# Where ScalarE makes the high part of the layer norm's output h: behind the exponential, or behind the copy of the transposed probabilities

**Profile.** One profiled execution on the slowest core, in us unless ns is written; L12 is line 12 of the kernel. 1 busy time (PEld: TensorE's weight loads), 2 busy tenths in 40 slices (PEclk: granted clock), 3 DMA queues, 4 the chain that ended last, 5 costly groups with the idle time before them and its releaser, 6 DMA issues.

```text
span 192.3 us, 6819 instructions; the slowest of 8 cores (186.9 to 192.3 us)
## 1 busy us (share of the span) xinstructions
PE 180.3 (94%) x2884; PEld 151.9 (79%) x2884; DVE 137.0 (71%) x280; ACT 127.2 (66%) x238; POOL 69.8 (36%) x117
## 2 busy tenths in 40 slices
PE   6659999989999999999999999999998899999995
PEld 6558889867777787778777787778886789799994
DVE  0350988779747669977776798887749989764752
ACT  3066888978855577877775679777744966866350
POOL 1170169684444404475440063840005360054100
PEclk9956999999999999999999999999999999999999
DMA  5892335040000000000000000000000000000101
GB/s 104 223 301 82 109 57 209 5 114 2 3 3 0 3 3 0 3 0 3 5 3 0 3 2 3 3 3 0 3 0 3 5 3 0 3 3 0 40 20 55
DMA packets 4110, 6.67 MB, mean 35 GB/s; under 512 B 976, under 2 KB 2384, under 8 KB 4080
## 3 DMA queue, kind: packets, MB, share of 16 engines
q1 hardware_dynamic: 3648, 5.97, 11.1%
q10 hardware_dynamic: 432, 0.27, 0.6%
HBM read 5.71 MB, written 0.52 MB: 32 GB/s over the span
## 4 chain that ended last, share of the span: by engine, by line
PE 63%; DVE 11%; POOL 9%; issue 8%; DMA 4%; ACT 3%; ACTq 0%; POOLq 0%
PE proj_ps L662 12%; PE proj_ps L663 9%; PE proj_ps L664 9%; PE scores_ps L728 7%; PE turn_ps L742 4%; PE heads_ps L755 4%; DMA be_col<-in_ln_b 4%; PE heads_ps L812 4%; PE sum_ps L662 4%; PE sum_ps L664 3%; PE sum_ps L663 3%; POOL z L318 3%; POOL h_lo L325 3%; DVE row_max L562 3%; DVE probs L565 2%
## 5 line engine op out<-in xcount | busy, mean ns | idle before, releaser
L562 DVE TENSOR_REDUCE row_max<-scores_ps 128x8 f32<-128x512 f32 x32 | 22.0, 687 | 19.8 <-PE scores_ps L728 19.8
L447 ACT ACTIVATE heads_hi<-heads_ps 128x512 fp32r<-128x512 f32 x32 | 19.2, 600 | 24.4 <-PE heads_ps L755 24.3
L571 DVE TENSOR_REDUCE row_sum<-probs 128x8 f32<-128x512 f32 x32 | 21.9, 683 | 11.6 <-ACT probs L441 10.9
L728 PEld LDWEIGHTS scores_ps<-keys,queries 64*64 64x64 f32 x1024 | 17.9, 134 | 11.7 <-issue 7.1
L575 DVE TENSOR_TENSOR probs<-probs,row_inv 128x512 f32<-128x512 f32 x32 | 23.3, 728 | 1.1
L582 DVE TENSOR_TENSOR heads_lo<-heads_ps,heads_hi 128x512 fp32r<-128x512 f32 x32 | 21.8, 682 | 2.3 <-ACT heads_hi L447 2.3
L307 POOL TENSOR_TENSOR var_eps<-mean_var,eps_sb 128x2 f32<-128x2 f32 (+1 forms) x8 | 1.6, 200 | 60.1 <-DVE mean_var L540 60.1
L441 ACT ACTIVATE probs<-probs 128x512 f32<-128x512 f32 x32 | 20.1, 627 | 5.0 <-DVE probs L565 5.0
L565 DVE TENSOR_TENSOR probs<-scores_ps,row_max 128x512 f32<-128x512 f32 x32 | 22.1, 692 | 1.1
L728 PE MATMUL scores_ps<-keys,queries 64*64 64x64 f32 x1024 | 22.2, 224 | 0.6 <-ACT queries L431 0.6
L431 ACT ACTIVATE queries<-proj_ps 128x512 f32<-128x512 f32 x32 | 19.0, 594 | 5.6 <-PE proj_ps L664 5.5
(11 more groups left out here) (118 smaller groups left out, 418.1 us busy)
## 6 DMA issues: line engine op xcount, KB each, us to landing
wo_raw<-in_wo SPq DMA_DIRECT2D x2, 512.0 KB, 6.4
wq_raw<-in_wq SPq DMA_DIRECT2D x2, 256.0 KB, 7.3
wv_raw<-in_wv SPq DMA_DIRECT2D x1, 512.0 KB, 8.7
wq_raw<-in_wq SPq DMA_DIRECT2D x1, 512.0 KB, 3.9
wp_raw<-in_wp SPq DMA_DIRECT2D x1, 512.0 KB, 6.5
out_y<-xs SPq DMA_DIRECT2D x8, 64.0 KB, 1.5
c_raw<-in_ctxT SPq DMA_DIRECT2D x1, 384.0 KB, 8.6
wk_raw<-in_wk SPq DMA_DIRECT2D x1, 384.0 KB, 3.9
```

Source lines behind the costliest of these rows:

```text
L562: dve.tensor_reduce(top, sc, AX_X, ALU.max).then_inc(max_done, 1)
L571: dve.tensor_reduce(row_sum[:, s % 2, :], e, AX_X, ALU.add).then_inc(norm_sum_done, 1)
L728: mm = pe.matmul(scores_ps[c * SEQ:(c + 1) * SEQ, r, (2 * j + b) * SEQ:(2 * j + b + 1) * SEQ], queries[rows, chunk, cols], keys[rows, chun ...
```

**Timings so far.**

| | before |
|---|---|
| time, median of 3 runs | 192.42 us (192.12 to 194.91) |
| profiled execution, its own time | 194.12 us |
| span of its slowest core (core 6) | 192.3 us |
| spans of the 8 cores | 186.9 to 192.3 us |
| busy: PE, DVE, ACT, POOL | 180.3, 137.0, 127.2, 69.8 us |
| chain that ended last, share by engine | PE 63%, DVE 11%, POOL 9%, issue 8%, DMA 4%, ACT 3% |

**Reference program.**

```python
# x: (128, 64, 128), context: (128, 64, 96); 16 heads of 64
def _attn(x, ctx, Wq, Wk, Wv, Wo, bo):
    q = (x @ Wq).reshape(b, n, HEADS, DHEAD)
    k = (ctx @ Wk).reshape(b, m, HEADS, DHEAD)
    v = (ctx @ Wv).reshape(b, m, HEADS, DHEAD)
    attn = softmax(einsum('bihd,bjhd->bhij', q, k) * scale)
    out = einsum('bhij,bjhd->bihd', attn, v).reshape(b, n, INNER)
    return out @ Wo + bo

h = _ln(x, g1, be1)
x = _attn(h, h, Wq1, Wk1, Wv1, Wo1, bo1) + x
h = _ln(x, g2, be2)
x = _attn(h, context, Wq2, Wk2, Wv2, Wo2, bo2) + x
h = _ln(x, g3, be3)
a, gate = split(h @ Wp + bp)
return a * gelu(gate) @ W2 + b2 + x
```

**Change tried.** In the steps 4, 13, 21 and 28, which hold a layer norm, ScalarE's call for `h_hi` moves in its list from behind the exponential of the step to behind the copy of the transposed probabilities. The copies of the second half of the step's projections and the copy of the transposed probabilities now stand ahead of it; the copy of the values stays behind it. No instruction is added, removed or changed.

```diff
                 exp(s)
-                if s in LN_TURN_AT:
-                    h_high(LN_TURN_AT[s])
                 for unit in units[len(units) // 2:]:
                     proj_copy(unit)
                 if s == 0:
                     split_high("wv", 0, INNER, w_loaded["wv", 0])
                 if s >= 1:
                     probsT_copy(s - 1)
+                if s in LN_TURN_AT:
+                    h_high(LN_TURN_AT[s])
                 for v in next_values(s):
                     proj_copy(("v", v, 0, None))
```

**Outcome.** Run time went up by 0.88%.

The changed kernel took 194.14 us (median of 21 runs) against 192.62 us for the kernel before on the same chips (median of 21 runs). The ratio is 1.0088, 95% interval 1.0063 to 1.0113: slower by 1.7 us (1.2 to 2.2). The ratio takes the fast runs alone, which is why it gives 1.7 us where the two medians differ by 1.5. The profiled execution took 194.66 us, with a span of 192.9 us on its slowest core, core 4.

What follows compares the result with a forecast made beforehand. TensorE was taken as the bound, waiting for GpSimd's low part of h. Three delays of 0.95 us sum to 2.85 us; less 0.3 us absorbed, +2.6 us gives 195.0 us, range 193.4 to 196.1 us.

Steps and rivals of the forecast that it cites:

- The delay of the high part: ScalarE, steps 4 and 13: two copies ahead of the high part of h make it 0.95 us later.
- The step that was mis-sized: TensorE's first projection behind a layer norm: the low part has no slack, so it moves by the same 0.95 us.
- What later work takes up: Stretches behind the delayed projections: they absorb some of the delay, 0.3 us taken off the sum.
- The case against: All four steps: earlier keys and probabilities free scores and heads, slack takes up the late projection; about 192.0 us, no own chance.

**Why the prediction was right in direction and too high in size.**

**What slowed the kernel.** The change puts two ScalarE copies ahead of the high part of h; GpSimd's two subtractions for the low part (h less its high part) start 0.98 us later but take 0.46 us less; TensorE, which takes the first projection of steps 5, 14 and 22 in order, waits for their end. Its wait for the low part grew from 0.5 us (2 times) to 2.7 us (3 times), and each of the three steps grew by about 0.51 us, 1.53 us in all, against 1.7 us (1.2 to 2.2) measured as time.

**The bound and the path.** The prediction said that TensorE is the bound and that the low part had no slack at the first projection behind a layer norm. Both held: the next projection started 0.15 us behind the subtractions' end before, and 0.14 us behind it after.

**The delay of the high part.** Forecast 0.95 us from ScalarE's spacing of half a microsecond a copy; measured 0.96.

**The step that was mis-sized.** The prediction moved TensorE's projection "by the same 0.95 us"; it moved by 0.51. That step takes GpSimd's 1.88 us for the two subtractions as fixed. They took that long only because VectorE's multiply of the probabilities by the row's inverse sum, which reads both of its inputs from SBUF, ran in the middle of them; in the changed kernel they begin when that multiply has 0.10 us left, and take 1.42. So 0.46 us of the delay came back in each step, 1.4 us in the three. The runs show that it is this collision: with ScalarE's order left alone and GpSimd merely told to wait for the multiply, the subtractions took 1.41 us and the step grew by 0.70 us for a start 1.17 us later; with the high part made only one copy later than in the kernel before, the subtractions still met the multiply, took 1.87 us, and the steps grew by 0.48 us on average, nearly the same loss as for two copies.

The Trainium skill's page "SBUF — State Buffer", section "Who interferes with whom", says that a VectorE instruction with two SBUF inputs contends with a GpSimd instruction that reads SBUF, that `tensor_tensor` with both inputs in SBUF does so, and that on trn2 `tensor_reduce` never does. This case's traces agree: the multiply and the subtractions stretch only where they overlap (0.69 to 0.90 us, 1.42 to 1.88 us), while VectorE's reduction of the scores, which reads TensorE's result from PSUM, took its usual 0.69 us beside the subtractions in the changed kernel. A `tensor_reduce` that reads SBUF, the sum of the probabilities, also kept its 0.69 us beside another GpSimd subtraction of the same shape (both begin at about 23.8 us on the changed kernel's slowest core).

**What later work takes up.** The prediction took off 0.3 us for it; nothing was taken up. The 28 other steps sum to 130.27 us before and 130.21 us after on a core at full clock, and with the high part a third copy later, another 0.48 us of delay cost another 0.48 us a step.

**The other side.** The case against was that keys and transposed probabilities come half a microsecond earlier and free the heads. In step 5 they did: the heads started 0.94 us behind the scores before and 0.52 behind them after. But TensorE then stood at the low part for 1.35 us instead of 0.37, so that gain was worth nothing. Step 28, whose h is wanted only behind the last step, was forecast to cost nothing, and took 6.04 us in both kernels.

With the true 0.51 us a step the sum is +1.5 us instead of +2.6. That the time fell in the forecast range, 193.4 to 196.1 us, owes something to luck: the range reached low enough, but the prediction had no reason for half of the delay to come back.

**What to carry to other kernels.**

Before shifting an instruction in time, look at what ran beside it on other engines: a duration read from the trace can hold a collision that goes away, or comes, with the shift. Here the price of a delay went in steps (one copy cost 0.48 us a step, the second 0.03, the third 0.48). And a gain for one TensorE input is worth nothing where the next instruction in TensorE's list waits for another input that has become later.

**What the runs showed of the hardware that was not expected.**

- In these traces, of two instructions that collide the one that starts second pays. In the kernel before, GpSimd's first subtraction started ahead of the multiply (82.84 against 83.23) and kept its 0.74 us, and the multiply took 0.90 instead of 0.69. GpSimd's second subtraction then started at 83.54, with 0.59 us of the multiply still to run, and took 1.18 instead of 0.74. With the high part one copy later the multiply started first (82.68 against 82.77) and kept its 0.69 us; the first subtraction took 1.19 and the second 0.72. The overlap of 0.10 us in the changed kernel lengthened neither.
- TensorE's clock fell behind a longer wait. With the high part three copies later, TensorE stood idle for 1.84 us in step 5 in front of the first projection; on three of the eight cores the granted clock was low for a stretch behind that wait. The windows of core 1 of that run, with the busy time of each engine in a stretch and the granted clock (PEclk) behind POOL's:

```profile
34.00:39.90 5.90, 4.11 (x87) 3.56 (x86) 5.12 (x9) 4.80 (x9) 3.51 (x7) 1.00 0.32 94
39.90:42.50 2.60, 2.56 (x6) 1.98 (x7) 0.04 (x1) 0.98 (x2) 1.95 (x4) 0.53 0.00 0
42.50:44.20 1.70, 1.70 (x8) 1.26 (x6) 1.46 (x3) 1.30 (x3) 0.00 (x0) 0.72 0.00 0
44.20:60.00 15.80, 15.80 (x249) 12.29 (x249) 10.74 (x19) 11.58 (x22) 6.37 (x12) 1.00 0.01 3
```

The clock was full (2.4 GHz) ahead of the projections, near its lower level (1.2 GHz) in the 2.6 us behind the wait, still at 0.72 on average in the next 1.7 us, and full again after that. That core's step 5 took 7.27 us where five cores took 5.67 to 5.71; the other two with a low clock took 6.69 and 7.28. In the changed kernel, whose wait there was 1.35 us, step 5 took 5.20 to 5.22 us on all eight cores. With the high part three copies later all eight cores had a wait of 1.82 to 1.84 us there, so the wait alone does not decide it; why three cores and not the other five is open.
